# A message-passing kernel whose edge stage gathers two packed tiles of source rows per chunk and spreads them by one-hot products, with the other sources' rows normed during the second layer

## The chip, the cores and the metric

The kernel runs on one core of a Trainium2 chip. The metric is the device time of one execution in microseconds, the median over the runs of one kernel. A core has TensorE (PE, matrix products into PSUM), VectorE (DVE), ScalarE (ACT), GpSimd (POOL, which here mostly issues indirect DMAs) and SyncE (SP, which here only issues DMAs). They run on their own and meet through semaphores.

## The reference, cut to what matters

```python
# N = 100000 nodes, D = 32; E = 50000 edges, sorted by dst; edge attributes of 16
cnt = segment_sum(ones, dst); final = x / 4; h = x
for _ in range(3):
    h = segment_sum(h[src], dst) / max(cnt, 1)
    final = final + h / 4
y = layernorm(x + final)                        # normed rows, one per node
fwd = mlp([y[dst], y[src], attr], W1f, ...)     # 80 -> 64 -> 32, relu after both
bwd = mlp([y[src], y[dst], attr], W1b, ...)
total = [segment_sum(fwd, dst), segment_sum(bwd, src)]
out = layernorm(y + mlp(total, W1n, ...))       # 64 -> 64 -> 32
```

A node with no incoming edge has h = 0 after every layer, so its y is the layer norm of x alone (the factor 5/4 only changes the epsilon).

## The kernel before, in words

The edges are cut into NCH = 98 chunks of 512, each of U = 4 tiles of 128 edges. Since the edges are sorted by dst, the targets of a tile lie in a window of 4 blocks of 128 nodes; their sources are anywhere.

The front stage (0 to 1317 us of the profile) first works out index tables. One of its loops looks up, for each chunk, which sources are active, that is, are a target of some edge themselves. For it SP loads lane numbers for two chunks at a time (L862, 49 loads into two buffers), ACT makes one-hots from them (L918, L922), PE multiplies and DVE picks (L608). From the active edges a list of CW = 2 packed tiles per chunk is made (get_c, slot). While this runs, POOL gathers rows of x for all 392 tiles (L398) into a ring of RING = 49 chunk buffers, each 128 x 128. Then come the three layers, 98 chunks each. Per chunk DVE multiplies the rows into windows (spread, L691), ACT makes lane one-hots (L936, L941), PE multiplies (L828), DVE adds the result into node_sums (L709). Layer 0 takes the 4 tiles of the ring and layers 1 and 2 only the two packed tiles, which POOL gathers from the means of the layer before (L415); the first gather of layers 1 and 2 waits for all stores of means. Gathers of chunk 49 on wait for the ring. In layer 2 DVE and ACT also norm the groups of 2048 nodes (L723 to L740, L946, L950), and SP stores y twice, by rows (y_rows, for gathers) and by lanes (y_lanes, for windows).

The edge stage (`edges_fast`, 1317 to 2611 us) runs a body per chunk on each engine. Each is a fixed program, in the order that the code gives:

- POOL, iteration s: four gathers of source rows for chunk s (L1580, y_rows into h_feat), alternating with four scatters with an add for chunk s-3 (L1587, h_sums into backward). It starts when DVE has made the indices of chunk s and the targets of chunk s-3 (put_ready).
- PE, chunk c: flow products of chunk c-1, then four transposes of feat (L1794, when the gathers of chunk c have landed), the hidden product (L1798), the sums of chunk c-1 (L1778, L1480) and the pick of the target rows of chunk c+1 (L1754).
- ACT: feat, y_hi of the next chunk, feat_t (L1848), y_mid, hi and mid of chunk c-1 (L1816, L1818), the hidden relu (L1855), the sums of c-1 (L1825).
- DVE: node sums and window one-hots (L1488, L1471), y_rest, h_flow of c-1 (L1673), h_same (L1714), y_lo (L1642), rest, two picks (L1633), lo, two picks, the gather indices of c+2 (L1628), and last the targets of chunk c-1 (L1693 to L1701), which raise put_ready.
- SP: the loads of the chunk ahead.

The node stage (2611 us to the end) makes the output.

Of the kernel before, what the change touches and what calls it, by code (L numbers as in the profile page):

```python
# [5 lines left out]
ALU = mybir.AluOpType  # L6
ACT = mybir.ActivationFunctionType
F32 = mybir.dt.float32
I32 = mybir.dt.int32
# [79 lines left out]
def gnn(nc, x, src, dst, edge_attr, W1f, b1f, W2f, b2f, W1b, b1b, W2b, b2b, W1n, b1n, W2n, b2n, out):  # L89
# [60 lines left out]
    place_dram = dram("place_dram", [NCH, CE], F16)  # L150
    lane_dram = dram("lane_dram", [NCH, CE], F16)
# [4 lines left out]
    with ExitStack() as ctx:  # L156
# [25 lines left out]
        w1e = sb("w1e", [F, 2 * H])  # L182
# [42 lines left out]
        def front():  # L225


            with ExitStack() as lctx:
# [36 lines left out]
                place_nat = carve([NCH, CE], F16, 2)  # L265
# [27 lines left out]
                get_c = tmp("get_c", [P, CTILES], I32)  # L293
# [10 lines left out]
                def fsem(name):  # L304
# [14 lines left out]
                         "rel_row_ready", "rel_spread", "list_ready", "lanes_off"))  # L319
                rows_in = [fsem(f"rows_in{h}") for h in range(2)]  # L320
# [38 lines left out]

                with nc.Block() as block:  # L360
                    @block.gpsimd
                    def _(pool):
# [29 lines left out]
                        for n in range(NCH):  # L392
                            if n >= GATHERS:
                                pool.wait_ge(*landed(n - GATHERS))
                            if n >= RING:
                                pool.wait_ge(spread_ready, n - RING + 1)
                            for u in range(U):
# [23 lines left out]
                    def _(dve):  # L421
# [11 lines left out]
                        for t in (w2e, w1n, w2n):  # L433
                            v.memset(t[:, :], 0.0).then_inc(emptied, 1)
                        v.memset(ones[:, :], 1.0)
                        v.memset(eps[:, :], EPS)
                        v.memset(eps16[:, :], 16 * EPS)
                        v.memset(one[:, :], 1.0)
# [61 lines left out]

                        def by_chunk(t):
                            return t.rearrange("p (c u) -> p c u", u=U)
# [115 lines left out]
                        v.tensor_scalar(act16, act_i, 0.0, None, ALU.add).then_inc(act_ready, 1)  # L618

# [13 lines left out]
                        step(v.tensor_scalar(slot, slot, -1.0, None, ALU.add))  # L633
                        for c in range(NCH):
# [5 lines left out]
                            ins.then_inc(pick_ready, 1)  # L640
                        dve.wait_ge(packed_ready, NCH)
# [92 lines left out]
                        def finish(g):  # L734
# [3 lines left out]
                            dve.wait_ge(inverted, g + 1)  # L738
                            hold(dve, y_stored[h], 32 * (g // 2))
                            v.tensor_tensor(out=y_out[h][:, :, :], in0=z[:, :, :], in1=wide(inv[:, :]),  # L740
                                            op=ALU.mult).then_inc(y_ready, 1)

                        for n in range(3 * NCH):
                            k, c = divmod(n, NCH)
                            products(n)
                            if c:
                                adds(n - 1)
                            if k == 2 and c >= 5:
# [15 lines left out]
                    def _(pe):  # L764
# [39 lines left out]
                        nc.tensor.matmul(bank[5][:, 0:TILES], ones16, act16, start=True, stop=True).then_inc(ranked, 1)  # L804
                        for c in range(NCH):
# [27 lines left out]
                    def _(sp):  # L833
# [25 lines left out]
                        sp.wait_ge(ids_out, 32)  # L859
                        for i in range(NCH // 2):  # L860
# [1287 lines left out]
```

## Time and profile before

| what | value |
|---|---|
| runs | 2916.74 us median of 3 (2916.51 to 2919.14) |
| the profiled execution | 2911.6 us, its span 2909.9 us |
| busy in the span | PE 1705.7, DVE 1898.5, ACT 1162.4, POOL 1974.7 us |
| indirect DMAs that POOL issues | 392 and 2 x 196 in the front, 392 gathers and 392 scatters in the edge stage |
| granted PE clock, mean over the span | 0.67 |

Busy time is the sum over the span; which engine sets the time of a stage is read from the idle time beside it and what ended it. The span is 1.7 us shorter than the profiled execution's own time, and that is 5.1 us below the median of the runs.

### The profile page before, as it was taken

To read this page: it belongs to the slowest core of one execution; us is meant where nothing else is said; L and a number is where in the kernel's file an instruction comes from. 1 tells how busy PE (TensorE), PEld (TensorE's weight loads), DVE (VectorE), ACT (ScalarE), POOL (GpSimd) and SP (SyncE) were. 2 spreads that over 40 slices of the span, in tenths; PEclk is the share of its full clock that TensorE was granted. 3 is DMA by queue.
4 is the path that set the end of the run, shared out by engine and by line. 5 is a ranking of instruction groups with operands and counts; after the bars stand their busy time and mean duration, and the time that the engine had idled before them with its cause. 6 is when DMAs were issued, how large, how long until landed. Compare 5 with 4: busy or idle time off the path is not lost. (4 is left out here: it accounts for less than half of the span.)

```text
span 2909.9 us, 57493 instructions
## 1 busy us (share of the span) xinstructions
PE 1705.7 (59%) x17179; PEld 1181.0 (41%) x17179; DVE 1898.5 (65%) x5238; ACT 1162.4 (40%) x2555; POOL 1974.7 (68%) x1687
## 2 busy tenths in 40 slices
PE   0333467636665555545666566666666665648886
PEld 0222356533333223323444444444444444436664
DVE  4988977735555888885555555555555555536887
ACT  0088079934443444443222222222222222215664
POOL 5977557767776644425888888888888888873332
PEclk9999987756666555555555555555555555559998
DMA  1044024423333544444443444444334444427775
GB/s 41 3 97 99 10 74 129 129 69 92 114 114 95 114 107 106 112 106 99 60 66 60 64 62 62 63 61 63 62 62 63 65 61 64 63 23 196 193 187 130
DMA packets 507129, 250.54 MB, mean 86 GB/s; under 512 B 349266, under 2 KB 431256, under 8 KB 507008
## 3 DMA queue, kind: packets, MB, share of 16 engines
q1 hardware_dynamic: 301980, 197.39, 24.6%
q0 software_dynamic: 94080, 25.79, 11.9%
q10 hardware_dynamic: 110948, 26.02, 4.6%
q8 instruction: 42, 0.69, 0.1%
q14 instruction: 79, 0.65, 0.1%
HBM read 152.06 MB, written 96.96 MB: 86 GB/s over the span
## 5 line engine op out<-in xcount | busy, mean ns | idle before, releaser
L828 PE MATMUL bank<-spread,lanes 128*128 128x128 f32 (+1 forms) x1568 | 535.2, 502 | 381.7 <-ACT lanes L941 242.6
L1587 POOL DMA_INDIRECT backward<-h_sums,h_put_src x392 | 635.9, 1622 | 120.8 <-issue 63.5
L828 PEld LDWEIGHTS bank<-spread,lanes 128*128 128x128 f32 x1568 | 358.2, 288 | 558.1 <-ACT lanes L941 391.2
L398 POOL DMA_INDIRECT ring<-in_x_dram,src_get x392 | 447.4, 1141 | 187.7 <-issue 115.2
L1580 POOL DMA_INDIRECT h_feat<-y_rows,h_get_src x392 | 406.0, 1036 | 178.2 <-issue 116.4
L709 DVE TENSOR_TENSOR node_sums<-node_sums,bank 128x128 f32 (+1 forms) x784 | 277.1, 353 | 114.2 <-PE bank L828 23.4
L1642 DVE TENSOR_TENSOR h_y_lo<-h_y_rest,h_y_mid 128x512 bf16<-128x512 f32 x98 | 67.9, 693 | 433.5 <-ACT h_y_mid L1835 433.5
L415 POOL DMA_INDIRECT late<-means,get_c x196 | 188.5, 962 | 173.4 <-DVE spread L691 125.6
L1794 PE MATMUL bank<-ident,h_feat 128*80 128x128 f32 x392 | 104.0, 421 | 342.3 <-DMA h_feat<-y_rows,h_get_src 342.3
L1848 ACT COPY h_feat_t<-bank 80x512 f32<-80x512 f32 x98 | 57.0, 582 | 571.3 <-PE bank L1794 571.3
L941 ACT ACTIVATE lanes<-off,one 128x256 f32<-128x256 f32 (+1 forms) x294 | 170.2, 579 | 206.4 <-PE bank L828 200.5
L415 POOL DMA_INDIRECT ring<-means,get_c x196 | 194.3, 991 | 71.7 <-issue 59.4
L1798 PE MATMUL bank<-h_feat_t,w1e 80*128 80x512 f32 x196 | 203.4, 1142 | 65.7 <-ACT h_feat_t L1848 65.7
L1794 PEld LDWEIGHTS bank<-ident,h_feat 128*80 128x80 f32 x392 | 58.3, 175 | 360.8 <-DMA h_feat<-y_rows,h_get_src 185.6
L1754 PE MATMUL bank<-h_y_hi,h_pick 128*128 128x32 bf16 x1568 | 135.7, 187 | 27.1 <-DVE h_pick L1633 27.1
L1768 PE MATMUL bank<-w2e,h_hid 128*128 128x64 f32 x784 | 150.6, 354 | 0.0
L1768 PEld LDWEIGHTS bank<-w2e,h_hid 128*128 128x128 f32 x784 | 134.7, 259 | 31.8 <-issue 31.8
L1931 POOL COPY s_fb<-node_sums 128x512 f32 (+1 forms) x49 | 34.4, 702 | 164.1 <-PE bank L1958 157.2
L1488 DVE TENSOR_TENSOR node_sums<-node_sums,bank 128x128 f32 x392 | 109.8, 280 | 51.5 <-PE bank L1480 26.8
L1471 DVE TENSOR_SCALAR h_hot<-steps,hot_at 128x512 bf16<-128x512 f16 x392 | 143.2, 366 | 0.0
L1480 PE MATMUL bank<-h_lo,h_hot 128*128 128x32 bf16 x1568 | 141.1, 190 | 0.0
L1480 PE MATMUL bank<-h_mid,h_hot 128*128 128x32 bf16 x1568 | 141.1, 190 | 0.0
(263 smaller groups left out, 4750.5 us busy)
## 6 DMA issues: line engine op xcount, KB each, us to landing
means<-node_sums SPq DMA_DIRECT2D x98, 256.0 KB, 2.1
backward<-zeros SPq DMA_DIRECT2D x98, 256.0 KB, 2.7
h_y_win<-y_lanes SPq DMA_DIRECT2D x392, 64.0 KB
h_rows<-src_padded SPq DMA_DIRECT2D x98, 256.0 KB
node_sums<-lane_dram SPq DMA_DIRECT2D x49, 256.0 KB
y_rows<-y_out SPq DMA_DIRECT2D x49, 256.0 KB, 2.3
y_lanes<-y_out SPq DMA_DIRECT2D x49, 256.0 KB, 3.0
h_at<-place_dram SPq DMA_DIRECT2D x98, 128.0 KB
```

What stands on the lines that cost most here:

```text
L398: pool.indirect_dma_start(ring[n % RING][:, u, :], None, x, bass.IndirectOffsetOnAxis(get[SRC][:, n, u:u + 1].bitcast(U32), 0)).then_inc(g ...
L415: pool.indirect_dma_start(row[:, j, :], None, means[k - 1], bass.IndirectOffsetOnAxis(get_c[:, CW * c + j:CW * c + j + 1].bitcast(U32), 0) ...
L709: v.tensor_tensor(out=o, in0=o, in1=bank[n % 2][:, u * w * D:(u + 1) * w * D].rearrange("p (m d) -> p m d", m=w), op=ALU.add).then_inc(add ...
L828: ins = nc.tensor.matmul(bank[h][:, u * w:(u + 1) * w], lanes[h][:, u, :], spread[h][:, u * w:(u + 1) * w], start=True, stop=True)
L941: nc.scalar.activation(lanes[h][:, 0:t, :], off[:, 0:t, :], ACT.Relu, bias=one[:, 0:1], scale=-1.0).then_inc(lanes_ready, 1)
L1471: return nc.vector.tensor_scalar(hot[:, u, :], steps[:, :], hot_at[:, bass.ds(c, 1), u:u + 1].squeeze(1), None, ALU.is_equal)
L1480: ins = nc.tensor.matmul(banks[u // 2][:, at:at + w], hot[:, u, m * P:(m + 1) * P], part[:, u, 0:w], start=(i == 0), stop=(i == len(parts) ...
L1580: pool.indirect_dma_start(feat[h][:, u, D:2 * D], None, means[2], bass.IndirectOffsetOnAxis(ix_get[h][:, u:u + 1].bitcast(U32), 0)).then_i ...
L1587: pool.indirect_dma_start(backward[u % 2], bass.IndirectOffsetOnAxis(ix_put[1 - h][:, u:u + 1].bitcast(U32), 0), sums[1 - h][:, u, 0:D], N ...
L1768: ins = nc.tensor.matmul(o, hid[h][:, u * P:(u + 1) * P], w2e[:, :], start=False, stop=(u == U - 1))
L1794: ins = nc.tensor.transpose(bank[h][0:F, u * P:(u + 1) * P], feat[h][:, u, :], ident[:, :])
L1798: nc.tensor.matmul(hid_bank[:, :], w1e[:, :], feat_t[h][:, :], start=True, stop=True).then_inc(hid_mm, 1)
```

## The change

In the edge stage a chunk's source rows no longer come from four gathers. POOL gathers only the two packed tiles of active rows (y_src, by get_c). ACT and DVE split them into three bf16 parts (s_parts), DVE makes a one-hot of 512 columns for each packed tile (unpack), and PE multiplies six times, 32 rows by 512 columns, into 32 further rows of the PSUM bank that holds the transposed features. The first layer's weights get those 32 rows as well (w1e has 128 rows). The rows of the other, inactive sources are loaded by SP from a new table, y0_rows. This table is made in the front: SP stores each chunk's gathered x rows (keep, into rows0) and in layer 1 DVE and ACT norm them in 49 groups of 8 tiles, with active edges' rows set to 0. The slot numbers go through DRAM (slot_dram). The ring's second use in layer 0 waits for the stores. POOL's program in the edge stage is written out without a loop.

```diff
@@ front, POOL and DVE
                             if n >= RING:
                                 pool.wait_ge(spread_ready, n - RING + 1)
+                                pool.wait_ge(kept[(n - RING) % GATHERS], 16 * ((n - RING) // GATHERS + 1))
...
+                        v.tensor_copy(slot_nat, bank[2][0:NCH, :]).then_inc(slot_ready, 1)
...
+                        def centre0(g):
...
+                            lchain.step(v.tensor_reduce(avg[:, 0:HB], x_in[h][:, 0:HB, :], AX, ALU.add))
+                            hold(dve, y0_ready, g)
+                            v.scalar_tensor_tensor(out=z[:, 0:HB, :], in0=half_wide(avg), scalar=-1.0 / D,
+                                                   in1=x_in[h][:, 0:HB, :], op0=ALU.mult, op1=ALU.add).then_inc(z0_ready, 1)
...
+                            if k == 1 and c >= 2:
+                                if c % 2:
+                                    spread0((c - 3) // 2)
+                                else:
+                                    if c >= 4:
+                                        finish0((c - 4) // 2)
+                                    centre0((c - 2) // 2)
+                            if k == 1 and c == NCH - 1:
+                                finish0(NG - 2)
+                                centre0(NG - 1)
+                                spread0(NG - 1)
+                                finish0(NG - 1)
@@ front, SP
+                        def keep(n):
...
+                            sp.wait_ge(*landed(n))
+                            hold(sp, kept[q], 16 * (n // GATHERS))
+                            sp.dma_start(rows0[:, n, :], ring[n % RING][:, :, :].rearrange("p u d -> p (u d)")
+                                         ).then_inc(kept[q], 16)
...
                         for i in range(NCH // 2):
                             hold(sp, off_ready, 2 * i - 2)
                             sp.dma_start(src_rows[i % 2], lane_dram[2 * i:2 * i + 2, :].unsqueeze(0).broadcast_to(
                                 [P, 2, CE])).then_inc(rows_in[i % 2], 16)
+                            while i and saved < 20 + i * 20 // 49:
+                                keep(saved)
+                                saved += 1
...
+                                if k == 0 and saved < NCH:
+                                    keep(saved)
+                                    saved += 1
@@ edge stage, SP
+                            hold(sp, unpack_ready, c - 1, alone=True)
+                            sp.dma_start(slot_at[h][:, :], slot_dram[bass.ds(c, 1), :].broadcast_to([P, CE])
+                                         ).then_inc(slot_in[h], 16)
                             hold(sp, turned, c - 1, alone=True)
+                            sp.dma_start(feat[h][:, :, D:2 * D], y0_rows[:, bass.ds(c, 1), :].rearrange(
+                                "p a (u d) -> p (a u) d", d=D)).then_inc(y0_in[h], 16)
@@ edge stage, POOL
-                            if scatter:
-                                pool_hold(pool, put_ready, s - 2)
-                                pool_hold(pool, sums_ready, s - 2)
+                        for n in range(NCH + 3):
+                            h = n % 2
+                            hold(pool, s_rest_ready, min(n, NCH) - 1)
+                            hold(pool, put_ready, n - 2)
+                            hold(pool, sums_ready, n - 2)
                             for u in range(U):
-                                if gather:
+                                if n < NCH and u % 2 == 0:
+                                    j = u // 2
                                     pool.indirect_dma_start(
-                                        feat[h][:, u, D:2 * D], None, means[2],
-                                        bass.IndirectOffsetOnAxis(ix_get[h][:, u:u + 1].bitcast(U32), 0)
+                                        y_src[h][:, j, :], None, means[2],
+                                        bass.IndirectOffsetOnAxis(get_c[:, CW * n + j:CW * n + j + 1].bitcast(U32), 0)
                                     ).then_inc(gathered[h], 16)
@@ edge stage, DVE
+                        def unpack_hots(c, h, j):
...
+                            for a in range(CW):
+                                ins = v.tensor_scalar(unpack[h][:, a, :], slot_at[h][:, :], slot_of[:, a:a + 1], None,
+                                                      ALU.is_equal)
...
+                                hold(dve, turned, c + 1)
+                                src_rest(c + 1, 1 - h)
                             if lag:
                                 flows(c - 1, 1 - h)
...
                             if ahead:
                                 y_split_lo(c + 1)
+                                src_lo(c + 1)
...
-                                stage_get(c + 2, h)
+                                unpack_hots(c + 1, 1 - h, j + h)
                             if lag:
                                 targets(c - 1, 1 - h)
@@ edge stage, PE
-                            hold(pe, gathered[h], 16 * U * (j + 1))
+                            hold(pe, y0_in[h], 16 * (j + 1))
+                            hold(pe, unpack_ready, c + 1)
+                            hold(pe, s_lo_ready, c + 1)
...
+                            for a in range(CW):
+                                for i, part in enumerate(s_parts):
+                                    ins = nc.tensor.matmul(bank[h][3 * D:, :], part[:, a, :], unpack[h][:, a, :],
+                                                           start=(a == i == 0), stop=(a == CW - 1 and i == 2))
@@ edge stage, ACT
+                        def src_hi(c, h, j):
+                            hold(act, gathered[h], 16 * CW * (j + 1))
+                            hold(act, turned, c)
+                            nc.scalar.copy(s_parts[0][:, :, :], y_src[h][:, :, :]).then_inc(s_hi_ready, 1)
...
                             hold(act, turned, c + 1)
+                            if ahead:
+                                src_hi(c + 1, 1 - h, j + h)
                             hold(act, hid_mm, c - 1)
-                            nc.scalar.copy(feat_t[h][:, :], bank[h][0:F, :]).then_inc(turned_out, 1)
+                            nc.scalar.copy(feat_t[h][:, :], bank[h][:, :]).then_inc(turned_out, 1)
```

The first place is SP's queue in the front, at the loads of the lookup loop. The loads of lane_dram are those of two chunks each (the first line stands for the index load ahead of them). Before:

```order
L851 DMA node_sums<-dst_padded 98x512
L855 DMA base_row<-base_dram 128x392
L858 DMA lane_dram<-node_sums 98x512
L862 DMA node_sums<-lane_dram 128x1024 x49
L865 DMA place_dram<-node_sums 98x512
```

And of the change, where rows<-ring is keep:

```order
L922 DMA lane_dram<-node_sums 98x512
L936 DMA node_sums<-lane_dram 128x1024 x2
L930 DMA rows<-ring 128x128 x20
L936 DMA node_sums<-lane_dram 128x1024 x2
L930 DMA rows<-ring 128x128
L936 DMA node_sums<-lane_dram 128x1024 x2
```

Behind the second of the 49 loads now stand 20 stores of gathered chunks, and one more behind every second or third load.

The second place is POOL's queue at the start of the edge stage: the gathers of the first chunks and the scatters that follow. Before:

```order
L1580 DMA h_feat<-y_rows,h_get_src 128x32 x13
L1587 DMA backward<-h_sums,h_put_src 100352x32
L1580 DMA h_feat<-y_rows,h_get_src 128x32
L1587 DMA backward<-h_sums,h_put_src 100352x32
L1580 DMA h_feat<-y_rows,h_get_src 128x32
```

And of the change:

```order
L1711 DMA h_y_src<-y_rows,get_c 128x32 x7
L1718 DMA backward<-h_sums,h_put_src 100352x32 x2
L1711 DMA h_y_src<-y_rows,get_c 128x32
L1718 DMA backward<-h_sums,h_put_src 100352x32 x2
L1711 DMA h_y_src<-y_rows,get_c 128x32
```

An iteration was gather and scatter four times over, and is now gather, two scatters, gather, two scatters.

The third place is ACT's body of one chunk in the edge stage. Before:

```order
L1842 COPY h_feat<-bank 128x4x32
L1831 CAST h_y_hi<-h_y_win 128x512
L1848 COPY h_feat_t<-bank 80x512
L1835 CAST h_y_mid<-h_y_rest 128x512
L1816 CAST h_hi<-h_flow 128x4x64
L1818 CAST h_mid<-h_rest 128x4x64
L1855 ACTIVATE h_hid<-bank,b1e 128x512
L1825 COPY h_sums<-bank 128x132
```

And of the change:

```order
L2004 COPY h_feat<-bank 128x4x32
L1984 CAST h_y_hi<-h_y_win 128x512
L1993 CAST h_s_part<-h_y_src 128x64
L2012 COPY h_feat_t<-bank 128x512
L1988 CAST h_y_mid<-h_y_rest 128x512
L1997 CAST h_s_part<-h_s_rest 128x64
L1969 CAST h_hi<-h_flow 128x4x64
L1971 CAST h_mid<-h_rest 128x4x64
L2020 ACTIVATE h_hid<-bank,b1e 128x512
L1978 COPY h_sums<-bank 128x132
```

The first cast of the gathered rows, which belong to the chunk after the one whose features are copied, stands ahead of the copy h_feat_t of this chunk, and the second behind y_mid.

## Rows read from the trace of the kernel before

**Rows 1.** Windows (PE, PEld, DVE, ACT, POOL busy; clock; DMA): layer 1, edge stage

```profile
658.00:923.00 265.00, 170.09 (x392) 102.14 (x392) 148.45 (x296) 117.72 (x294) 195.21 (x198) 0.65 0.39 112
...
1317.00:2611.00 1294.00, 818.78 (x12250) 562.46 (x12250) 700.90 (x2273) 350.20 (x786) 1041.83 (x784) 0.56 0.41 62
```

**Rows 2.** Groups by line, 1800 to 2100 us: busy, mean ns, idle before

```profile
L1587 POOL DMA_INDIRECT backward<-h_sums,h_put_src x92 | 149.7, 1627 | 28.0 <-issue 15.9 <-DMA backward<-h_sums,h_put_src 12.2
L1580 POOL DMA_INDIRECT h_feat<-y_rows,h_get_src x92 | 95.8, 1042 | 28.0 <-issue 28.0
...
L1633 DVE TENSOR_SCALAR h_pick<-h_at,h_node_of 128x512 bf16<-128x512 f16 x92 | 29.5, 362 | 0.0
...
L1714 DVE TENSOR_TENSOR h_same<-h_rows,src_col 128x512 bf16<-128x512 int32 x22 | 15.2, 691 | 0.0
...
L1673 DVE TENSOR_SCALAR h_flow<-bank 128x256 f32<-128x256 f32 x22 | 9.2, 420 | 8.4 <-PE bank L1768 8.3
L1628 DVE TENSOR_SCALAR h_get_src<-src_get_row 128x4 int32 x23 | 8.8, 381 | 0.0
```

**Rows 3.** Timeline of one chunk's path: start, us, engine, line

```profile
1901.63 0.82 PE L1764 MATMUL bank<-h_b_part,h_ones 1*128 1x256 bf16 x3
...
1905.94 1.08 PE L1794 MATMUL bank<-ident,h_feat 128*80 128x128 f32 x4 [1.60 <-DMA h_feat<-y_rows,h_get_src]
...
1907.06 0.58 ACT L1848 COPY h_feat_t<-bank 80x512 f32<-80x512 f32 x1 [4.54 <-PE bank L1794]
...
1908.19 0.69 DVE L1642 TENSOR_TENSOR h_y_lo<-h_y_rest,h_y_mid 128x512 bf16<-128x512 f32 x1 [2.72 <-ACT h_y_mid L1835]
...
1911.88 0.48 DVE L1701 TENSOR_SCALAR h_put_src<-h_put 128x4 int32<-128x4 f32 x1
```

**Rows 4.** Timeline: a chunk's last gather, twice, and the second's feat_t

```profile
1903.45 0.99 POOL L1580 DMA_INDIRECT h_feat<-y_rows,h_get_src  x1 [0.30 <-issue]
...
1916.83 0.99 POOL L1580 DMA_INDIRECT h_feat<-y_rows,h_get_src  x1 [0.30 <-issue]
...
1921.20 0.58 ACT L1848 COPY h_feat_t<-bank 80x512 f32<-80x512 f32 x1 [7.07 <-PE bank L1794]
```

**Rows 5.** Timeline in layer 2: DVE's spread, and the gather that waited

```profile
1101.36 0.69 DVE L691 TENSOR_TENSOR spread<-late,into_c 128x512 f32<-128x512 f32 x1
1102.80 0.94 POOL L415 DMA_INDIRECT late<-means,get_c  x1 [1.68 <-DVE spread L691]
```

**Rows 6.** Timeline: feat_t of chunks 1, 2, 4 and 97; a last scatter

```profile
1338.95 0.58 ACT L1848 COPY h_feat_t<-bank 80x512 f32<-80x512 f32 x1 [2.72 <-PE bank L1794]
1348.74 0.58 ACT L1848 COPY h_feat_t<-bank 80x512 f32<-80x512 f32 x1 [2.71 <-PE bank L1794]
...
1371.01 0.58 ACT L1848 COPY h_feat_t<-bank 80x512 f32<-80x512 f32 x1 [5.35 <-PE bank L1794]
...
2588.84 0.58 ACT L1848 COPY h_feat_t<-bank 80x512 f32<-80x512 f32 x1 [7.44 <-PE bank L1794]
...
2591.07 1.55 POOL L1587 DMA_INDIRECT backward<-h_sums,h_put_src  x1 [0.30 <-issue]
```

**Rows 7.** Timeline of the front: lookup one-hots, gather of chunk 19, layer 0

```profile
156.25 0.72 ACT L922 ACTIVATE node_sums<-node_sums,one 128x512 bf16<-128x512 bf16 x1
...
194.05 0.94 POOL L398 DMA_INDIRECT ring<-in_x_dram,src_get  x1 [0.30 <-issue]
...
282.90 0.72 ACT L922 ACTIVATE node_sums<-node_sums,one 128x512 bf16<-128x512 bf16 x1
...
383.65 1.27 DVE L691 TENSOR_TENSOR spread<-ring,into 128x512 f32<-128x512 f32 x2
```

**Rows 8.** Timeline in layer 2: the norm's z, then lanes and product

```profile
1292.82 0.69 DVE L727 SCALAR_TENSOR_TENSOR z<-avg,blend 128x512 f32<-128x512 f32 x1
...
1294.79 0.51 ACT L941 ACTIVATE lanes<-off,one 128x256 f32<-128x256 f32 x1
...
1295.35 2.08 PE L828 MATMUL bank<-spread,lanes 128*128 128x256 f32 x4 [2.79 <-ACT lanes L941]
```

## What the change does to the time, predicted before it ran

> **What bounds the kernel now.** I read the windows by stage first, then the groups by line in the middle of the edge stage, then the timeline of single chunks. In the edge stage the reader is to see POOL busy for 1041.83 of 1294 us, PE for 818.78 and DVE for 700.90 [rows 1]. POOL's real share is higher, since ahead of each of its DMAs stand 0.30 us that no wait explains: in 300 us its 92 scatters of 1.627 us and 92 gathers of 1.042 us have 28.0 us of idle time ahead of each kind [rows 2]. A chunk costs POOL 4 x (1.627 + 0.304) + 4 x (1.042 + 0.304) = 13.11 us. The period of the chunks is (2588.84 - 1371.01) / 93 = 13.10 us [rows 6]. So POOL issues without a break and sets the pace, and PE waits for the last gather of the chunk (1.60 us in the chunk shown) before it transposes [rows 3].
>
> **What is removed.** Two of four gathers: 2 x 1.346 = 2.69 us a chunk. POOL's own floor becomes 4 x 1.931 + 2 x 1.346 = 10.42 us. If POOL still set the pace the stage would lose 2.7 x 98 = 263 us. I hold that it doesn't, for the new order closes a loop of waits that is longer than 10.42 us.
>
> **The loop.** Three lines of the code make it. POOL's iteration n, its gathers too, starts when put_ready tells that DVE has made the targets of chunk n-3, which is the last thing in DVE's body n-2. The new first cast on ACT (src_hi of chunk n) needs both gathers of chunk n. And this cast stands ahead of feat_t of chunk n-1. So from feat_t of one chunk to feat_t of the next runs one closed chain. Before, the gathers of a chunk were needed a whole body later, by the transposes of chunk n, and the loop spanned two periods. Its parts:
>
> - From feat_t to the end of the targets. Before: 1907.06 to 1912.36, 5.30 us, with h_put_src long here at 0.48 [rows 3]; I take 5.1, as the tiny operations there vary by 0.2. Now DVE does src_rest and h_flow and h_same behind the turn, where they stood ahead of it: h_flow 0.420 and h_same 0.691 [rows 2] and some 0.2 for src_rest end about when y_mid is ready, 1.13 us after feat_t, where DVE idled (2.72 us before y_lo) [rows 3]; shift 0.05. src_lo adds 0.17. Two unpack one-hots cost like two picks, 2 x 0.31 overlapped (0.362 each alone), and the index copy of 0.381 goes [rows 2]; a short wait for the sums takes part of it. Together 5.1 + 0.45 = 5.55. Bounds 5.3 and 5.9.
> - From the end of the targets to POOL's first gather. When POOL stands at a wait on DVE, its DMA starts 1102.80 - 1102.05 = 0.75 us after the release [rows 5]. Taken: 0.75. Bounds 0.3 (the gap inside a row of DMAs) and 0.85.
> - Gather, scatter, scatter, gather: 1.042 + 0.304 + 1.627 + 0.304 + 1.627 + 0.304 + 1.042 = 6.25 [rows 2]. The scatters don't wait for each other's landing: back to back, the last ones stand 0.30 us apart [rows 6].
> - From the end of the last gather to its use. In the chunk shown PE starts 1905.94 - 1904.44 = 1.50 us later. In the next chunk feat_t comes 1921.20 - 1917.82 = 3.38 us after it, less 1.12 for the transposes and ACT's start, which is 2.26 [rows 3, 4]. The later one had a row load of SP's right ahead of it, and in the new order SP's loads fall earlier in the period. I take 1.6, bounds 1.5 and 2.9 (behind two scatters it can be later than either).
> - The cast itself until feat_t starts: 0.15.
>
> Sum: 5.55 + 0.75 + 6.25 + 1.6 + 0.15 = 14.3 us, against 13.1. Bounds, each part at its end: 13.4 and 16.1.
>
> The Trainium skill (DMA: Bandwidth & Descriptors, section Anatomy of one DMA) puts the fixed cost of such a DMA at about 2.0 us. The trace shows 1.50 and 2.26, so it agrees in the middle; by the page's figure the loop would be an estimated 14.7 us.
>
> **PE beside the loop.** Chunk 2's feat_t comes 9.79 us after chunk 1's, when no gather is late and POOL doesn't scatter yet [rows 6]: PE's own body. Six products of 512 columns are added. Three of 256 columns take 0.82 us with 0.35 for the last, so 0.235 from start to start, 0.47 for 512 columns and 2.8 for six, at a granted clock about 0.5 [rows 1, 3]. With 0.4 for the cast and the later lo, 13.0 us. That is below 14.3, so PE has 1.3 us in hand; at full clock it would have more. The rest of DVE's and ACT's new work is inside the loop or hidden by it.
>
> **Sum of the edge stage.** Chunk 0 and 1: PE's 2.8 and 3.2 more. Chunks 2 and 3: 14.3 for 9.8, 9.0 more. Chunk 4: 14.3 for 12.5, 1.8 more. The 92 chunks to number 96: 1.2 each, 110. The last one has no gather ahead, -1. The three iterations of scatters at the end follow the targets as before. Together +126 us.
>
> **The front, up to layer 0.** SP stores the gathered chunks 0 to 19 behind the second of 49 loads for the lookup, and waits for each to land. The last gather of chunk 19 ends at 194.99 [rows 7]. With 1.5 to land, two issues of 0.3 and some 2.5 for the load, ACT gets its lane numbers for chunk 4 at about 199.5, one-hot at 200.2. ACT's pace is (282.90 - 156.25) / 92 = 1.377 us a chunk; 93 chunks on, the loop ends at 328.2, where it ended at 282.90: +45 us. Nothing hides it: layer 0 starts at 383.65 behind it [rows 7], and the second half of POOL's gathers of x can't start before layer 0 frees the ring, so layer 0 doesn't catch up. Further the inactive flags and slot_nat on DVE, +1, and SP's 49 stores in layer 0, hidden by DVE's work but for the last ones, +1.
>
> **Layer 1.** It is bound by POOL: 195.21 us busy of 265 for 198 gathers, plus 0.30 each, 254 us, 2.6 a chunk [rows 1]. Now every two chunks DVE norms 8 tiles. The pattern is that of layer 2: z, ACT's square, then its lanes, then PE's product, then DVE's adds. From z's end (1293.51) to the lanes' end (1295.30) it takes 1.8 us, at half the square's width 1.6. The product takes 2.08 at the low clock [rows 8]. Two adds (0.9) and six half-width operations follow (0.420 for 256 columns [rows 2], small ones 0.2 to 0.25, overlapped: 1.7). 1.6 + 2.1 + 0.9 + 1.7 = 6.3 for two chunks, and 5.2 at full clock, where POOL's 2 x 2.6 = 5.2 stands. With the clock of this layer at 0.65 [rows 1] I take 5.8: 0.3 a chunk, +30; bounds 0 and +54. The last group's steps stand ahead of the last adds: +4.
>
> **Total.** 126 + 45 + 2 + 30 + 4 = +207. On the profiled execution's 2911.6 us that gives 3119; the median of the runs lies 5.1 higher, so 3124 us.
>
> **Rivals.**
>
> 1. The loop doesn't bind, as the gathers land early or POOL doesn't wait at put_ready. Then PE sets the pace with 13.0: chunks 0 to 3 cost 12 us, 93 chunks gain 0.1 each. Edge stage about 0, total 2917 + 81 = 2998. For it: each part of the loop has slack in single rows. Against: before, POOL had no idle time with the targets made 6 us ahead, and that slack is exactly what the new need for the next chunk's gathers takes.
> 2. PE at full clock and the loop short, so that POOL's 10.42 sets the pace: 92 x -2.7 = -248, total 2917 + 81 + 10 - 248 = 2760. To end on the faster side it must win back the 81 us of the front, so the loop must be under 12.2 us, 2.1 less than worked out, and PE's body too. For it: PE gets denser, from 63% of the stage busy at a granted clock of 0.56 [rows 1] to about 80%, so more of it could run at the higher of its two levels. Against: the loop's parts are POOL, DVE and ACT. The Trainium skill (TensorE: Matmul & The Clock Gate, What's actually happening) lets activity release the clock; by that rule PE's body would fall from 13.0 to an estimated 8, and that changes nothing while the loop is 14.3.
> 3. The loop is longer: the gather behind two scatters lands late (2.9), and DVE's fast one-hots stretch POOL's descriptors. 15.6 us: +120 more, total 3244.
> 4. The loads of the front are not blocked, the loop is: 3124 - 45 = 3079.
>
> **How the numbers follow.** My forecast (loop at 14, front blocked) 0.58, its own range 3060 to 3190. Rival 1: 0.15. Rival 2: 0.08. Rival 3: 0.11. Rival 4: 0.08. The time is that of the first. The range, 2985 to 3215, takes in rivals 1 and 4 and part of 3, and leaves out rival 2. About 0.2% is what a measurement of this kernel can tell from no change. Of rival 1, 0.02 may fall within it: faster 0.08, same 0.02, slower 0.90.
>
> **What would show it.** POOL would stand idle about 4 us a chunk, released by h_put_src; ACT's cast of h_y_src would wait for the DMA, and feat_t would come every 14.3 us; PE would wait for feat_t rather than for a gather. In the front ACT would wait from about 158 to 199 us for SP's load, with SP held by a gather, and layer 0 would start at about 430. Layer 1 would take about 300 us from 265. Wrong would be: POOL without idle time in the edge stage, a period under 13, or PE without a wait.

## The result, and the profile of the changed kernel

The changed kernel takes 3131.0 us (median of 4 runs, 3130.4 to 3131.7) against 2916.6 us before; the ratio is 1.0733, 95% interval [1.0715, 1.0752]. It is slower by 7.3%, where 3124 us was forecast. The profiled execution has a span of 3128.4 us, 218.5 more than before.

First the windows of the changed kernel by stage: lookup and index tables, layer 0, layer 1, layer 2, edge stage, node stage (columns as in [rows 1]).

```profile
0.00:426.00 426.00, 120.68 (x1993) 88.70 (x1993) 318.86 (x1157) 133.43 (x197) 255.85 (x217) 1.00 0.22 51
426.00:700.00 274.00, 160.23 (x784) 137.91 (x784) 168.36 (x491) 219.59 (x548) 199.48 (x200) 0.70 0.40 119
700.00:1015.00 315.00, 194.56 (x392) 111.35 (x392) 229.72 (x588) 143.61 (x393) 187.87 (x193) 0.54 0.44 131
1015.00:1410.00 395.00, 200.24 (x392) 114.65 (x392) 335.98 (x685) 175.54 (x433) 188.91 (x196) 0.50 0.48 105
1410.00:2830.00 1420.00, 967.54 (x12838) 612.59 (x12838) 737.31 (x2571) 370.71 (x986) 827.44 (x588) 0.66 0.44 69
2830.00:3128.00 298.00, 235.00 (x1372) 173.45 (x1372) 223.10 (x343) 164.36 (x295) 97.17 (x98) 0.92 0.69 173
```

In the edge stage POOL's busy share fell from 1041.83 of 1294 us [rows 1] to 827.44 of 1420, and the stage became longer. PE is now the busiest with 967.54 of 1420 us, so it too stands idle for a third of the stage, and its granted clock rose from 0.56 to 0.66.

The longest waits of the changed kernel between 2000 and 2300 us, 21 chunks (total us, times, longest):

```profile
ACT h_s_part L1993 <- DMA h_y_src<-y_rows,get_c: 142.3, 21, 7.1
DVE h_s_rest L1767 <- ACT h_s_part L1993: 125.2, 21, 6.4
POOL h_y_src L1711 <- DVE h_put_src L1846: 90.5, 21, 4.5
PEld bank L1950 <- ACT h_feat_t L2012: 87.5, 21, 5.9
PE bank L1950 <- ACT h_feat_t L2012: 75.2, 21, 5.4
```

And POOL's and PE's groups by line in that stretch, which answer to [rows 2]:

```profile
L1718 POOL DMA_INDIRECT backward<-h_sums,h_put_src x84 | 133.1, 1585 | 25.6 <-issue 25.6
L1711 POOL DMA_INDIRECT h_y_src<-y_rows,get_c x42 | 44.5, 1059 | 96.9 <-DVE h_put_src L1846 90.5 <-issue 6.4
...
L1945 PE MATMUL bank<-h_unpack,h_s_part 128*32 128x512 bf16 x126 | 42.2, 487 | 0.0
L1950 PE MATMUL bank<-h_feat_t,w1e 128*128 128x512 f32 x42 | 39.3, 1030 | 75.2 <-ACT h_feat_t L2012 75.2
```

Four waits, each once a chunk: POOL stands 4.3 us for DVE's targets, ACT 6.8 us for POOL's gathered rows, DVE 6.0 us for ACT's cast, and PE 3.6 us for feat_t. POOL, ACT and DVE wait in a ring, each for the one before: that is how a closed loop looks. PE waits beside it, and the ring doesn't wait for PE: in the chunk below DVE works from 2112.43 to 2117.57 with no wait for a product. No engine is above 70% busy. Now the loop itself, one chunk of it from feat_t to feat_t in the timeline; it answers to [rows 3, 4].

```profile
2112.23 0.58 ACT L2012 COPY h_feat_t<-bank 128x512 f32<-128x512 f32 x1
...
2117.40 0.17 DVE L1846 TENSOR_SCALAR h_put_src<-h_put 128x4 int32<-128x4 f32 x1
...
2118.36 1.14 POOL L1711 DMA_INDIRECT h_y_src<-y_rows,get_c  x1 [4.42 <-DVE h_put_src L1846]
2119.81 1.69 POOL L1718 DMA_INDIRECT backward<-h_sums,h_put_src  x1 [0.30 <-issue]
2121.80 1.56 POOL L1718 DMA_INDIRECT backward<-h_sums,h_put_src  x1 [0.30 <-issue]
2123.66 1.02 POOL L1711 DMA_INDIRECT h_y_src<-y_rows,get_c  x1 [0.30 <-issue]
...
2126.17 0.24 ACT L1993 CAST h_s_part<-h_y_src 128x64 bf16<-128x64 f32 x1 [6.60 <-DMA h_y_src<-y_rows,get_c]
2126.32 0.58 ACT L2012 COPY h_feat_t<-bank 128x512 f32<-128x512 f32 x1
```

The parts of this chunk: 5.34 us to the end of the targets, 0.79 to POOL's start, 6.32 for gather, scatter, scatter, gather, 1.49 until the cast and 0.15 until feat_t. As means over the stage: 5.35, 0.79, 6.23, and 1.93 for the last two, which is 14.30.

The copies feat_t of chunks 0, 1, 2, 4, 96 and 97, for [rows 6]:

```profile
1430.63 0.58 ACT L2012 COPY h_feat_t<-bank 128x512 f32<-128x512 f32 x1
1441.20 0.58 ACT L2012 COPY h_feat_t<-bank 128x512 f32<-128x512 f32 x1
1455.03 0.58 ACT L2012 COPY h_feat_t<-bank 128x512 f32<-128x512 f32 x1
...
1483.29 0.58 ACT L2012 COPY h_feat_t<-bank 128x512 f32<-128x512 f32 x1
...
2798.57 0.58 ACT L2012 COPY h_feat_t<-bank 128x512 f32<-128x512 f32 x1
2808.75 0.58 ACT L2012 COPY h_feat_t<-bank 128x512 f32<-128x512 f32 x1 [3.35 <-PE bank L1945]
```

The period from chunk 4 to chunk 96 is (2798.57 - 1483.29) / 92 = 14.30 us. At both ends, where POOL isn't awaited, it is shorter: 10.57 us from chunk 0 to 1, and 10.18 at the last one, which waits for PE's products.

The front: SP's queue, ACT's first one-hot after its wait, and the start of layer 0, for [rows 7].

```profile
142.52 52.16 SPq L930 DMA_DIRECT2D rows<-ring  x11
194.73 0.90 SPq L936 DMA_DIRECT2D node_sums<-lane_dram  x2
...
198.34 0.72 ACT L1023 ACTIVATE node_sums<-node_sums 128x512 bf16<-128x512 f16 x1 [48.97 <-DMA node_sums<-lane_dram]
...
425.91 1.27 DVE L706 TENSOR_TENSOR spread<-ring,into 128x512 f32<-128x512 f32 x2
```

SP's queue stands on the stores of gathered rows until 194.68 us, ACT waits 48.97 us for its lane numbers, and layer 0 starts at 425.91 instead of 383.65.

Where the 218 us went, stage by stage, each read as the difference of two starts:

| stretch | before | after | difference | predicted |
|---|---|---|---|---|
| start to layer 0 | 383.65 | 425.91 | +42.3 | +46 |
| layer 0 | 274.6 | 274.1 | -0.5 | +1 |
| layer 1, first to last spread | 252.1 | 303.3 | +51.2 | +30 |
| from there to layer 2 | 12.6 | 17.4 | +4.8 | +4 |
| layer 2 | 374.6 | 373.9 | -0.8 | 0 |
| to feat_t of chunk 0 | 33.5 | 36.1 | +2.6 | +2.8 |
| chunks 0 to 4 | 40.0 | 52.7 | +12.7 | +14.0 |
| chunks 4 to 96 | 1203.8 | 1315.3 | +111.5 | +110 |
| chunk 96 to 97 | 14.0 | 10.2 | -3.9 | -1 |
| last scatters and nodes | 321.1 | 319.7 | -1.4 | 0 |

### The profile page after: what moved, and what is told of

It is laid out like the page before. It is cut to its first block and busy times, and to the rows that moved or that the text cites. A ratio compares the mean times of both kernels' runs of the same rounds, so it can differ in the third digit from the quotient of the medians.

```text
span 3128.4 us, 59513 instructions
## 1 busy us (share of the span) xinstructions
PE 1878.2 (60%) x17771; PEld 1238.6 (40%) x17771; DVE 2013.3 (64%) x5832; ACT 1207.2 (39%) x2851; POOL 1756.7 (56%) x1491
## 5 line engine op out<-in xcount | busy, mean ns | idle before, releaser
L892 PE MATMUL bank<-spread,lanes 128*128 128x128 f32 (+1 forms) x1568 | 555.0, 514 | 416.6 <-ACT lanes L1046 325.2
L1718 POOL DMA_INDIRECT backward<-h_sums,h_put_src x392 | 621.0, 1584 | 125.7 <-issue 118.5
L1711 POOL DMA_INDIRECT h_y_src<-y_rows,get_c x196 | 206.4, 1053 | 508.8 <-DVE h_put_src L1846 428.0
L1767 DVE TENSOR_TENSOR h_s_rest<-h_y_src,h_s_part 128x64 f32<-128x64 f32 x98 | 23.0, 235 | 573.3 <-ACT h_s_part L1993 573.3
L1950 PE MATMUL bank<-h_feat_t,w1e 128*128 128x512 f32 x196 | 179.9, 1016 | 333.6 <-ACT h_feat_t L2012 333.6
L1993 ACT CAST h_s_part<-h_y_src 128x64 bf16<-128x64 f32 x98 | 23.9, 244 | 651.6 <-DMA h_y_src<-y_rows,get_c 643.1
L1945 PE MATMUL bank<-h_unpack,h_s_part 128*32 128x512 bf16 x588 | 202.9, 500 | 0.0
L1950 PEld LDWEIGHTS bank<-h_feat_t,w1e 128*128 128x128 f32 x196 | 42.1, 268 | 393.4 <-ACT h_feat_t L2012 393.4
L1914 PE MATMUL bank<-w2e,h_hid 128*128 128x64 f32 x784 | 158.4, 368 | 0.0
L1914 PEld LDWEIGHTS bank<-w2e,h_hid 128*128 128x128 f32 x784 | 142.0, 272 | 34.2 <-issue 34.2
L1602 PE MATMUL bank<-h_hi,h_hot 128*128 128x32 bf16 x1568 | 140.7, 189 | 0.0
```

Source lines behind the costliest of these rows:

```text
L892: ins = nc.tensor.matmul(bank[h][:, u * w:(u + 1) * w], lanes[h][:, u, :], spread[h][:, u * w:(u + 1) * w], start=True, stop=True)
L1602: ins = nc.tensor.matmul(banks[u // 2][:, at:at + w], hot[:, u, m * P:(m + 1) * P], part[:, u, 0:w], start=(i == 0), stop=(i == len(parts) ...
L1711: pool.indirect_dma_start(y_src[h][:, j, :], None, means[2], bass.IndirectOffsetOnAxis(get_c[:, CW * n + j:CW * n + j + 1].bitcast(U32), 0 ...
L1718: pool.indirect_dma_start(backward[u % 2], bass.IndirectOffsetOnAxis(ix_put[1 - h][:, u:u + 1].bitcast(U32), 0), sums[1 - h][:, u, 0:D], N ...
L1914: ins = nc.tensor.matmul(o, hid[h][:, u * P:(u + 1) * P], w2e[:, :], start=False, stop=(u == U - 1))
L1945: ins = nc.tensor.matmul(bank[h][3 * D:, :], part[:, a, :], unpack[h][:, a, :], start=(a == i == 0), stop=(a == CW - 1 and i == 2))
```

## The experiments

**The stores of SP in the front.** Only the places of the stores change: the first eight stand behind the fourth double load, then comes one behind about every second load, and the rest stand behind the loop.

```diff
-                            while i and saved < 20 + i * 20 // 49:
+                            while i > 2 and saved < 7 + i * 25 // 49:
```

> The changed kernel, with SP's stores of gathered chunks in the lookup loop paced so that none is waited for: the first behind the fourth load, one more about every second load, the rest behind the loop. Theory: the 42 us that layer 0 starts later (425.9 after 383.65) is SP held by the landing of chunk 19. Layer 0 starts at 384 to 387 and the time is 3089 to 3093, with every later stage as long as in the changed kernel. Rival: the extra writes and the gathers' own pace cause the delay, so layer 0 still starts at 415 or later and the time stays above 3118.

Measured: 3095.1 us, ratio 1.0616 [1.0595, 1.0637]. This is 2 us above the range expected. Layer 0 starts at 387.26, layer 1 takes 302.4 us and the period is 14.31, both as in the change. So the blocked loads cost 38.7 us of the front's 42.3. In the total 36 of them show, as the last chunk's period is 12.58 us here and 10.18 in the change. The 3.6 us that stay are no more than the differences between runs: with this front layer 0 starts between 384.37 and 387.96 in three versions, and with the front of the change between 425.91 and 428.87 in eight.

**Both gathers ahead of the wait.** This is a link of the loop that is a choice of order, not of data: the gathers of chunk n need nothing that DVE makes for the scatters.

```diff
-                            hold(pool, put_ready, n - 2)
-                            hold(pool, sums_ready, n - 2)
-                            for u in range(U):
-                                if n < NCH and u % 2 == 0:
-                                    j = u // 2
+                            if n < NCH:
+                                for j in range(CW):
...
+                            hold(pool, put_ready, n - 2)
+                            hold(pool, sums_ready, n - 2)
+                            for u in range(U):
```

> The changed kernel, with POOL's two gathers of chunk n put ahead of the wait for the targets of chunk n-3, so that only the scatters wait. Theory of the loop: gather, scatter, scatter, gather fall out of the chain from one chunk's feat_t to the next, and the period falls from 14.3 us to PE's body, 11.4 (the period less PE's wait, in the changed kernel) to 13.0 (worked out ahead): the time is 2880 to 3010, and POOL's idle time moves to the scatters. Rival: PE's added products and not the loop set the 14.3, so the period stays at 14.0 or more and the time above 3100.

Measured: 2786.2 us, ratio 0.9563 [0.9547, 0.9579]. The period falls to 10.58 us, further than expected. Its POOL groups and its window between 1900 and 2200 us:

```profile
L1718 POOL DMA_INDIRECT backward<-h_sums,h_put_src x114 | 188.6, 1654 | 36.8 <-issue 33.2 <-DVE h_put_src L1846 2.2 <-DMA backward<-h_sums,h_put_src 1.4
L1708 POOL DMA_INDIRECT h_y_src<-y_rows,get_c x58 | 58.7, 1012 | 17.7 <-issue 16.8 <-DMA backward<-h_sums,h_put_src 0.9
```

```profile
1900.00:2200.00 300.00, 223.78 (x3771) 155.64 (x3772) 221.90 (x738) 105.30 (x282) 245.84 (x172) 0.80 0.57 94
```

POOL again issues without a break, and its floor explains the period: 4 x (1.654 + 0.30) + 2 x (1.012 + 0.30) = 10.44. I had expected PE to hold it higher. It doesn't, and its granted clock is 0.80 in this stretch.

**One gather later.** The other way: a third scatter stands between the two gathers, the work is the same.

```diff
-                                if n < NCH and u % 2 == 0:
-                                    j = u // 2
+                                if n < NCH and u % 3 == 0:
+                                    j = u // 3
```

> The changed kernel, with the second gather of a chunk one scatter later (gather, three scatters, gather, scatter), the number of DMAs being the same. Theory of the loop: a scatter and its gap, 1.585 + 0.30 = 1.9 us, are added to the chain: the period goes from 14.3 to 16.2 and the time to 3131 + 92 x 1.9 = 3305 (3290 to 3320). Rival (POOL's load or PE's products set the period): no change, 3125 to 3140.

Measured: 3315.7 us, ratio 1.1373 [1.135, 1.1395]; period 16.15, which is 1.86 more for a scatter that takes 1.585 + 0.30 = 1.89 [the group of line 1718 above]. POOL's instructions are the same in number and length, and only their order moved the time by 185 us.

**A third of the products.** PE spreads only the first of the three parts, so two products are left of six; the features of the active sources are then rounded to bf16.

```diff
-                                for i, part in enumerate(s_parts):
+                                for i, part in enumerate(s_parts[:1]):
...
-                                                           start=(a == i == 0), stop=(a == CW - 1 and i == 2))
+                                                           start=(a == i == 0), stop=(a == CW - 1))
```

> The changed kernel, with the spread made from the first of the three bf16 parts only, so two products of 512 columns a chunk on PE in place of six (the lower bits of the active sources' rows are left out of the result; ACT and DVE still make all parts). Theory of the loop: PE waits for the gathers through feat_t anyway, 3.6 us a chunk, and the four products less only lengthen that wait: 3125 to 3135. Rival: the products are on the path, 4 x 0.45 us less a chunk, 92 x 1.8 = 165 us less: 2965.

Measured: 3130.9 us, ratio 1.0739, period 14.31: no change. PE only waits longer for feat_t, and at a lower clock. The window between 2000 and 2300 us and that wait:

```profile
2000.00:2300.00 300.00, 189.30 (x2668) 123.79 (x2667) 156.28 (x547) 78.37 (x210) 177.39 (x126) 0.58 0.44 69
```

```profile
PE bank L1950 <- ACT h_feat_t L2012: 102.0, 22, 6.1
```

The new products aren't on the path of the change.

**Gathers first, but behind the wait.** Gather, gather and then four scatters, with the wait on the targets where the change has it.

```diff
-                            for u in range(U):
-                                if n < NCH and u % 2 == 0:
-                                    j = u // 2
+                            if n < NCH:
+                                for j in range(CW):
...
+                            for u in range(U):
```

> The changed kernel, with both gathers of a chunk ahead of its four scatters, but still behind the wait for the targets. Theory of the loop: two scatters with their gaps, 2 x 1.89 = 3.8 us, leave the chain, 14.3 - 3.8 = 10.5, beside POOL's own 10.4 and PE's body: a period of 10.5 to 11.5 and a time of 2780 to 2875. Rival: what matters is that the gathers don't wait for the targets at all (as when they stand ahead of the wait), and the order is nothing: the period stays above 13.5 and the time above 3055.

Measured: 2907.0 us, ratio 0.9975 [0.9964, 0.9985], period 11.94. The direction is right, 224 us less than the change, but the size was missed: the time lies 32 us above the range expected, and the period 0.4. Two of its waits between 1900 and 2200 us:

```profile
ACT h_s_part L1993 <- PE bank L1945: 58.8, 11, 5.5
...
ACT h_s_part L1993 <- DMA h_y_src<-y_rows,get_c: 48.8, 14, 5.3
```

In 14 of 25 chunks the cast waits for the gather, in the other 11 for PE. The periods alternate between about 10.7 and 13.0 us. So the loop is short enough to meet PE's own body in some chunks, and I had added up the loop alone. That is read from these waits and isn't tested. Why the two cases take turns instead of settling on one isn't shown.

**The products once more, with the gathers ahead.** The second experiment and the fourth together, to see whether PE holds the shorter period.

> The kernel with the gathers ahead of the wait, and the spread made from the first part only (two products of 512 columns in place of six; the lower bits of the active sources' rows are left out of the result). Theory: with the loop open POOL sets the pace again, 4 x (1.654 + 0.30) + 2 x (1.012 + 0.30) = 10.4 us, so the period stays at 10.4 to 10.6 and the time at 2770 to 2790. Rival: PE's body sets the 10.58, and four products less bring the time under 2740.

Measured: 2794.2 us, ratio 0.959 [0.9563, 0.9617], period 10.75, both just above the ranges expected. It is not faster than the version with six products (2786.2 us); whether it is slower the overlapping intervals don't tell. Its window between 1900 and 2200 us:

```profile
1900.00:2200.00 300.00, 233.90 (x3593) 158.68 (x3594) 218.41 (x735) 105.46 (x282) 242.12 (x169) 0.65 0.55 93
```

Here the granted clock is 0.65 and PE is busy 233.90 us; with all six products it is 0.80 and 223.78 us. Less work for PE went with a lower clock and more busy time. Four products less did not bring the period under POOL's floor of 10.44, so PE's products don't set the time in this version either.

**No norm in layer 1.** VectorE and ScalarE leave out the norm of the inactive sources; SP's loads and stores of the table stay, with zeros for content.

```diff
-                            if k == 1 and c >= 2:
-                                if c % 2:
-                                    spread0((c - 3) // 2)
-                                else:
-                                    if c >= 4:
-                                        finish0((c - 4) // 2)
-                                    centre0((c - 2) // 2)
...
-                                    sp.wait_ge(y0_ready, g + 1)
+                                    sp.wait_ge(r0_in[g % 2], 16 * (g // 2 + 1))
...
-                                                 y_out[g % 2][:, 0:GB // 2, :].rearrange("p b d -> p (b d)")
+                                                 zeros[:, 0:GB // 2 * D]
```

> The changed kernel without the norm of the inactive sources' rows on DVE and ACT in layer 1 (their rows are left out: SP stores zeros in their place, with as many loads and stores as before). Theory: this work's chain with lanes and product makes layer 1 longer, from 252 us between its first and last spread to 303 us, and the gap behind it from 12.6 to 17.4. Both come back: 3131 - 51 - 4 = 3076 (3068 to 3084), and the edge stage's period stays at 14.3. Rival: SP's loads and stores or the DMA traffic make layer 1 longer, so it stays at 290 us or more and the time above 3115.

Measured: 3085.1 us, ratio 1.0588 [1.0567, 1.0609], so 46 us less, and 1 us above the range expected. Layer 1 takes 261.7 us and the gap behind it 13.2. Of the 51.2 us in layer 1, 41.6 are the norm's; 9.6 stay. POOL's gathers in layer 1 show where they are, first before (658 to 923 us), then in this run (703 to 978 us):

```profile
L415 POOL DMA_INDIRECT ring<-means,get_c x193 | 191.5, 992 | 58.8 <-issue 58.8
```

```profile
L428 POOL DMA_INDIRECT ring<-means,get_c x194 | 202.0, 1041 | 59.1 <-issue 59.1
```

Without the norm POOL sets the pace of this layer again, and each of its gathers takes 0.049 us longer: 194 x 0.049 = 9.5 us. What is left of the change in this layer is SP's loads and stores, but that they make the gathers longer is argued and not shown.

**The order of ScalarE in layer 1.** How does the norm cost 42 us where DVE is busy 229.72 and POOL 187.87 of 315 us, so that neither is full? The timeline of the changed kernel between 802 and 807 us:

```profile
802.47 0.42 DVE L773 SCALAR_TENSOR_TENSOR z<-avg,x_in 128x256 f32<-128x256 f32 x1
...
802.92 0.42 ACT L1062 ACTIVATE sq<-z 128x256 f32<-128x256 f32 x1 [2.46 <-DVE z L773]
803.25 0.68 ACT L1041 ACTIVATE off<-lane_no,lane_c_at 128x128 f32<-128x128 f32 x2
...
803.96 0.51 ACT L1046 ACTIVATE lanes<-off,one 128x256 f32<-128x256 f32 x1
...
804.52 1.13 PE L892 MATMUL bank<-spread,lanes 128*128 128x256 f32 x4 [2.09 <-ACT lanes L1046]
...
806.55 2.08 PE L892 MATMUL bank<-spread,lanes 128*128 128x256 f32 x4 [0.90 <-ACT lanes L1046]
```

ACT stands for z, 2.46 us, and behind the square stand the lanes that PE waits for, 2.09 us. These lanes need nothing of the norm. The experiment issues those of the next chunk ahead of the square, in layer 1 and by the same lines in layer 2:

```diff
-                            lane_hots(n)
+                            if n <= NCH:
+                                lane_hots(n)
+                            if NCH <= n < 3 * NCH - 1:
+                                lane_hots(n + 1)
```

> The changed kernel with one move in ScalarE's order in layer 1 alone: the one-hot rows of the lanes of the next chunk are issued ahead of the other sources' square and root, where in the change they stand behind them. In the changed kernel's trace layer 1 takes 303 us (first spread 699.99, last spread 1003.26) against 252 before, and there TensorE waits for ScalarE's lanes while ScalarE's square waits for VectorE's z. If that queue behind the square is the main cost of the norm in layer 1, the time falls by 28 to 48 us, to 3083 to 3103 us, with layer 1 at 255 to 275 us. If the norm costs by its sheer work (VectorE is busy 230 of the 303 us, and SyncE's loads and stores lie in between) or if the squares, now later, hold something else, the time stays within 10 us of 3131.

Measured: 3097.8 us, ratio 1.0614 [1.0597, 1.0632]; layer 1 takes 269.1 us, the period of the edge stage is 14.30. So 34.2 of the 41.6 us were a matter of what stands ahead of what, and 7.4 of the norm stay. Layer 2 takes 373.8 us as in the change (373.9), so the move there did nothing.

**The fixes together.** First the stores of SP and the gathers ahead:

> The gathers ahead of the wait and SP's stores in the lookup loop paced, together. Theory: the two costs lie in different stages and add: 2786 - 36 = 2750 (2743 to 2757). Rival: the edge stage or layer 0 takes some of it back, 2765 or more.

Measured: 2744.6 us (2739.5 to 2746.0), ratio 0.9421 [0.9406, 0.9437]; the two fixes add up. Then the lanes as well:

> The version with both gathers of a chunk ahead of the wait and with SyncE's paced stores (2744.6 us), and with it the move of the lanes of layer 1. If the moves are independent and the first theory on the lanes holds: 2745 less 28 to 48, 2697 to 2717 us. If the norm costs by its sheer work: 2735 to 2755 us.

Measured: 2708.8 us (2703.2 to 2713.4), ratio 0.9276 [0.9256, 0.9297]. Layer 0 starts at 387.96, layer 1 takes 265.7 us, the period is 10.61. This version is faster than the kernel before by 7.2%. It keeps every part of the change's computation and moves only orders.

## Why the prediction held, and where its steps missed

**The loop.** Every part came out within its bounds: 5.35 us to the targets (5.55 was predicted), 0.79 to POOL's start (0.75), 6.23 for the four DMAs (6.25), 1.93 from the last gather to feat_t (1.75), in sum 14.30 as predicted. The errors of the first and the last part offset each other. That it is this loop and not a sum that happens to agree is shown by two experiments on its links: a scatter more in it adds 1.86 us, and gathers ahead of the wait open it. Products that lie beside it went without effect. Rival 1 is refuted by POOL's wait of 4.3 us in every chunk, rival 3 by the period, and rival 4 by the start of layer 0.

For the last part, the Trainium skill (Perfetto Trace Analysis, section DMA Instruction — SWDGE (GPSIMD)) says that such an instruction's end in the profile is the end of its descriptors and not of the transfer. The trace agrees: the cast starts 1.49 us after the gather's end in the chunk shown. Whoever ends the loop at the gather's end gets a period 1.8 us too short.

**PE's body was mis-sized.** The prediction put it at 13.0 us, for a granted clock about 0.5. The trace shows 10.57 us at the first chunk and 10.18 at the last, which waits for PE's products. What was wrong is the clock and not the work. The last chunk, which does the same work in three versions, shows it; the windows of the change, of the run with SP's stores moved, and of that with both fixes:

```profile
2798.57:2808.75 10.18, 8.83 (x131) 5.59 (x131) 7.96 (x27) 3.08 (x10) 4.85 (x4) 0.66 0.15 5
```

```profile
2761.43:2774.01 12.58, 11.24 (x131) 6.87 (x131) 7.97 (x27) 3.07 (x10) 6.93 (x5) 0.51 0.18 6
```

```profile
2406.83:2416.73 9.90, 7.55 (x131) 5.31 (x131) 8.11 (x27) 3.08 (x10) 6.61 (x5) 0.83 0.19 8
```

At a granted clock of 0.51 the body takes 12.58 us. That is near the 13.0 worked out, and as much as the 9.79 us of before [rows 6] and the 2.8 of the six products. At 0.66 it takes 10.18 and at 0.83 it takes 9.90. The clock of the stage rose to 0.66. It did not matter for the change, where 14.3 binds. It matters in two places: the last chunk gained 3.9 us and not 1, and the version with gathers ahead runs at 10.6 us, which a body of 13.0 would forbid. Rival 2 names that state (PE at the higher clock, POOL's 10.42 as the pace, 2760 us) and was rightly left out for this order of gathers. With the gathers ahead its pace came true: a period of 10.58 and 2786.2 us, with the front and layer 1 as they are. The rule of the Trainium skill that was weighed there (TensorE: Matmul & The Clock Gate, section What's actually happening), activity releases the clock, agrees in direction: 0.56 before, 0.66 in the change, 0.80 with the gathers ahead. The 8 us that the prediction estimated by it were not reached: at 0.83 the body took 9.90.

**The front.** Predicted were +45 for the blocked loads and +1 for tables; +42.3 came. Restoring the loads gives back 38.7 us of layer 0's start (425.91 to 387.26). ACT has its lane numbers at 198.34 us, where 199.5 was predicted. The mechanism is right; the 3.6 us that are left don't stand out of the differences between runs.

**Layer 1 was mis-sized.** +30 was taken between bounds of 0 and +54, and +51.2 came. The step that failed is the average over two clocks: 5.8 us for two chunks, halfway between 5.2 at full clock and 6.3 at the low one. The trace shows a granted clock of 0.54 in this layer against 0.65 before [rows 1], so the slow chain of 6.3 us held nearly always: 303.3 / 49 = 6.19 us for two chunks, and in 40 of 48 pairs over 6.0. A mean of 0.54 is the lower of the clock's two levels, 1.2 of 2.4 GHz, nearly all the time. The product at 804.52 in the timeline above, with 1.13 us, is one of the few at the higher level; the next one takes 2.08. The chain had been found, from z through the square to the lanes and the product [rows 8], and moving the lanes shows that it was the cause of 34 us. A term was missing as well: the prediction gave SP's loads and stores in this layer nothing, and without the norm 9.6 us stay.

**The sum.** Front +42.3 (+46 predicted), the three layers +54.7 (+35), edge stage and after +121.5 (+126): together +218.5 where +207 was worked out. The loop carried the sum; two terms too high by 4 and 4.5 us hid part of the one too low by 20. The forecast of 3124 is nearer to 3131.0 than the sum is, and that is luck: 5.1 us were added for the distance of the median from the profiled execution, and in the changed kernel this distance is 0.6 (3131.0 against 3130.4).

## What to carry to other kernels

When a change makes a result needed earlier than before, draw the ring of waits, and add up one turn of it. Here the period was its length, though POOL, the busiest engine in it, was busy for only 58% of the stage. An engine's order is the cheapest thing to move: here three edits that put what needs nothing ahead of what waits turned +7.3% into -7.2%. Stores that wait for their data don't belong ahead of loads that others wait for in one queue.

## What was unexpected of the hardware

With less work PE can be busy for longer. In the version with gathers ahead, two products instead of six in each chunk lowered the granted clock between 1900 and 2200 us from 0.80 to 0.65 and raised PE's busy time from 223.78 to 233.90 us. In the change itself the same edit took the clock from 0.67 to 0.58 between 2000 and 2300 us; there the busy time fell, from 205.31 to 189.30 us. With the gathers ahead POOL's scatters are a little longer than in the change, 1.654 us against 1.585, and its gathers a little shorter, 1.012 against 1.059.

One gather of the front takes some 60 times as long as those around it, in both kernels (60.18 us before, 60.19 in the change). In the changed kernel VectorE runs 98 instructions on two tensors back to back in that time, 59.1 us of them:

```profile
72.57 60.19 POOL L411 DMA_INDIRECT ring<-in_x_dram,src_get  x1 [0.30 <-issue]
```

```profile
L567 DVE TENSOR_TENSOR node_sums<-lane_no,node_sums 128x512 bf16<-128x512 f32 x98 | 59.1, 681 | 0.0
```

That the one holds the other is suggested by the times and was not tested.
